# Softmax attention in a language-model tower: products with v in runs of two steps, three buffers of probabilities, products for maxima between the scores

## The chip, the core and the metric

The kernel runs on one core of a Trainium2 chip. The metric is the device time of one execution in microseconds (us). Five engines run their own instruction streams and meet at semaphores: TensorE (PE, with its weight loads shown apart as PEld), VectorE (DVE), ScalarE (ACT), GpSimd (POOL) and SyncE (SP, which issues DMAs here).

## The reference

Two layers of a small language model on 4 x 1024 tokens of width 192: an embedding, then softmax attention, an expert layer, a linear attention and a second expert layer. The change is in the first attention alone. It has 12 heads of width 16:

```python
qkv = jnp.einsum('bnhd,hde->bnhe', xh, W_qkv) + b_qkv
q, k, v = jnp.split(qkv, 3, axis=-1)
scale = jnp.asarray(f, x.dtype) ** 0.5
scores = jnp.einsum('bihd,bjhd->bhij', q, k) / scale
p = jax.nn.softmax(scores, axis=-1)
attn = jnp.einsum('bhij,bjhd->bihd', p, v)
```

## The kernel before

`softmax_attention` works on 12 groups, each one batch row and four heads (`GH`), with 1024 queries and keys. A group has 16 steps (`STEPS`): a step takes one half of the queries (512, `HALF`) and one block of 128 keys. Keys lie on the partitions of the scores, queries along the free dimension.

Each step does four things. `scores` (L749) makes the scores of its four heads, two heads (a pair) at a time, as products of bf16 parts of q and k (L763, L767); the row's maximum, which must be known before, enters as one more row of the product. Its two heads lie in the upper and lower half of the array's rows, so that two matmuls run side by side. ScalarE's `exps` (L677) reads the two banks of each pair and writes float32 probabilities to `probs`, which has two buffers, by the step's parity. `times_v` (L796) multiplies them with v: eight matmuls, four at a time in the array's four groups of 32 columns, accumulated over eight steps in PSUM bank `OUT`. And for a later group, `produce` (L771) makes four products q k for maxima, one PSUM bank each (L783), which VectorE's `maximum` (L622) reduces to a maximum per query (L625).

These products use a ring of three PSUM banks (`SLOTS`); turned outputs (L792) and turned maxima (L787) use it as well. The list `order` (L523) numbers all users of the ring; the i-th takes slot i mod 3, and waits on `ring_free` until what was three places earlier has been read. The products of a group run six steps (`AHEAD`) ahead of it, so the last six steps of the group before the last, and all 16 of the last, have none.

The order on TensorE is written out by hand at the end of the function (L852 to L861). For each step it issues the scores of the next step, two products for maxima, the product with v of this step, then the tail (a turned output or turned maxima, in three steps of 16) and the other two products for maxima. Scores of a step overwrite the banks of the step before, pair by pair, and wait on `exp_done` (L759). ScalarE waits on `pv_done` (L684) before it overwrites a buffer of probabilities. After every eight steps ScalarE copies the finished output (`copy_out`, L688), TensorE turns it, ScalarE takes it from the ring (`take_turned`, L692), VectorE makes reciprocals (L640) and GpSimd divides (L606). Turned maxima go to memory and back into `q_rest` by DMA (`load_max`, L535), ahead of the first scores of their group.

Ahead of the loop the first group's maxima are found in another way (`join`, L642), which writes a scratch that is never read, `unread` (L464).

Of the kernel before, what the change touches and what calls it, by code (L numbers as in the profile page):

```python
# [17 lines left out]
BF16 = mybir.dt.bfloat16  # L18
# [6 lines left out]
P = 128  # L25
# [7 lines left out]
TB = S // P  # L33
H, HD = 12, 16
GH = 4
# [394 lines left out]
def softmax_attention(nc, a, s):  # L430
# [10 lines left out]
    with ExitStack() as ctx:  # L441
        new_sem = s.semaphores

        def sb(name, shape, dt=F32):
            return ctx.enter_context(nc.sbuf_tensor("sa_" + name, shape, dt))

        ps, v_nat, attn = s.psum, s.v_nat, s.attn
        HALF = 512
        SLOTS = 3
        OUT = 4 + SLOTS  # L450
        STEPS = 2 * TB
# [1 line left out]
        IT = HALF // P  # L453
        q_main, q_rest, k_main, k_rest, loaded = s.q_main, s.q_rest, s.k_main, s.k_rest, s.loaded
        v_ext = sb("v_ext", [P, NG, TB, GH, W])
        probs = sb("probs", [P, 2, GH, HALF])
        out_t = sb("out_t", [P, 2, HALF])
        half_max = sb("half_max", [P, NG, GH, TB, 2])
        row_max = sb("row_max", [P, NG, GH, TB])
# [1 line left out]
        inv = sb("inv", [P, 2, IT, GH])  # L461
        turned = sb("turned", [P, 2, HALF])
        k_neg = sb("k_neg", [P, 2, GH // 2, HALF], BF16)
        unread = sb("unread", [P, 2, 2, HALF], BF16)  # L464
        count_up = sb("count_up", [P, P], I32)
        max_dram = nc.dram_tensor("max_rows_dram", [NG, GH * TB, P], BF16, kind="Internal").ap()

# [22 lines left out]
        def max_units(n, first, last):  # L490
            return [("max", n, k // (4 * TB) * 2 + k % 2, k // 4 % TB, k // 2 % 2) for k in range(first, last)]
# [10 lines left out]
        def split_units(n, st):  # L502

            if st < STEPS - AHEAD:
                return max_units(n + 1, (AHEAD + st) * PER, (AHEAD + st + 1) * PER) if n + 1 < GROUPS else []
            k = st - (STEPS - AHEAD)
            return max_units(n + 2, k * PER, (k + 1) * PER) if n + 2 < GROUPS else []

        def tail_units(n, st):

            tail = []
            if st == 1 and n > 0:
                tail.append(("out", n - 1, 1))
            if st == TB + 1:
                tail.append(("out", n, 0))
            if st == STEPS - AHEAD + 1 and n + 1 < GROUPS:
                tail.append(("rows", n + 1))
            if st == STEPS - 1 and n == GROUPS - 1:
                tail.append(("out", n, 1))
            return tail  # L520

        steps = [(n, st) for n in range(GROUPS) for st in range(STEPS)]
        order = [u for n, st in steps for u in split_units(n, st)[:2] + tail_units(n, st) + split_units(n, st)[2:]]  # L523
        place = {u: i for i, u in enumerate(order)}

        def turn(i):

            return (RING0 + i) % SLOTS, (RING0 + i) // SLOTS
# [146 lines left out]
        @block.scalar  # L675
        def _(act):
            def exps(n, st):  # L677
                b, g = divmod(n, NG)
                for pair in range(2):
                    act.wait_ge(scores_done[g], START + 2 * STEPS * b + 2 * st + pair + 1)  # L680
                    if pair == 0 and (n > 0 or st >= 2):

                        pn, pst = (n, st - 2) if st >= 2 else (n - 1, STEPS + st - 2)
                        act.wait_ge(pv_done[pn % NG], START + STEPS * (pn // NG) + pst + 1)  # L684
                    nc.scalar.activation(probs[:, st % 2, 2 * pair:2 * pair + 2, :], ps[:, 2 * pair:2 * pair + 2, :],  # L685
                                         ACT.Exp, scale=SCALE0).then_inc(exp_done[g], 1)

            def copy_out(n, half):  # L688
                act.wait_ge(pv_done[n % NG], START + STEPS * (n // NG) + TB * (half + 1))
                nc.scalar.copy(out_t[:, half, :], ps[:, OUT, :]).then_inc(out_copied[half], 1)  # L690

            def take_turned(n, half, r, k):  # L692

                act.wait_ge(ring_full[r], START + k + 1)
                if n > 0:
                    act.wait_ge(out_done, START + 2 * n + half - 1)
                nc.scalar.copy(turned[:, half, :], ps[:, 4 + r, :]).then_inc(ring_free[r], 1)

            def take_rows(n, r, k):

                act.wait_ge(ring_full[r], START + k + 1)
                if n >= NG:
                    act.wait_ge(max_stored[n % NG], START + 16 * (n // NG))
                nc.scalar.activation(max_rows[:, n % NG, :], ps[0:GH * TB, 4 + r, 0:P], ACT.Identity, scale=-1.0
                                     ).then_inc(ring_free[r], 1)

            def take_tail(n, st):
                for unit in tail_units(n, st):
                    (take_turned if unit[0] == "out" else take_rows)(*unit[1:], *turn(place[unit]))

            def difference_relu(i):

                act.wait_ge(differences, START + joins.index(i) + 1)
                if i >= 2:
                    act.wait_ge(joined, START + 2 * sum(j <= i - 2 for j in joins))
                bank = 4 * (i % 2)
                nc.scalar.activation(probs[:, i % 2, 0:2, :], ps[:, bank:bank + 2, :], ACT.Relu).then_inc(relus, 1)

            def negate(g):
                act.wait_ge(loaded[g], START + 16 * LOADS)  # L720
                for p in range(GH // 2):
                    nc.scalar.activation(k_neg[:, g, p, :], k_main[:, g, p, HALF:2 * HALF], ACT.Identity, scale=-1.0
                                         ).then_inc(negated, 1)

            negate(0)
            for i in range(len(before)):
                if i == PAIRS - 1:
                    negate(1)
                if i == ROWS:
                    act.wait_ge(rows_turned, START + 1)  # L730
                    nc.scalar.activation(max_rows[:, 0, :], ps[0:GH * TB, 4 * (i % 2), 0:P], ACT.Identity, scale=-1.0
                                         ).then_inc(rows_taken, 1)
                else:
                    difference_relu(i)
            act.wait_ge(joined, START + 2 * len(joins))
            for i, (n, st) in enumerate(steps):
                exps(n, st)
                if st == 0 and n > 0:
                    copy_out(n - 1, 1)
                if st == TB:  # L740
                    copy_out(n, 0)
                if i > 0:
                    take_tail(*steps[i - 1])
            copy_out(GROUPS - 1, 1)
            take_tail(*steps[-1])

        @block.tensor
        def _(pe):
# [47 lines left out]
            def times_v(n, st):  # L796
                b, g = divmod(n, NG)
                half, kt = st // TB, st % TB
                if st == 0:
                    pe.wait_ge(v_ready[g], START + b + 1)  # L800
                if kt == 0 and (n or half):

                    pe.wait_ge(out_copied[1 - half], START + n + half)
                pe.wait_ge(exp_done[g], START + 2 * STEPS * b + 2 * st + 2)
                for hd in range(GH):
                    last = nc.tensor.matmul(ps[hd * W:(hd + 1) * W, OUT, :], v_ext[:, g, kt, hd, :],  # L806
                                            probs[:, st % 2, hd, :], start=(kt == 0), stop=(kt == TB - 1))
                last.then_inc(pv_done[g], 1)

            def differences_of(i, n, p, qt):  # L810
# [38 lines left out]
            pe.wait_ge(ones_row, START + 2)  # L849
            for pair in range(2):  # L850
                scores(0, 0, pair)
            for i, (n, st) in enumerate(steps):  # L852
                split, following = split_units(n, st), steps[i + 1:i + 2]
                for pair in range(2):
                    for step in following:
                        scores(*step, pair)
                for unit in split[:2]:
                    produce(unit, *turn(place[unit]))
                times_v(n, st)
                for unit in tail_units(n, st) + split[2:]:  # L860
                    produce(unit, *turn(place[unit]))  # L861


def close_attention(nc, a, s):
# [1735 lines left out]
def tower(nc, a, out):  # L2600
    with ExitStack() as ctx:
# [34 lines left out]
        with (nc.sbuf_tensor("v_nat", [P, NT, D], F32) as s.v_nat,  # L2636
              nc.sbuf_tensor("q_main", [P, NG, GH // 2, S], BF16) as s.q_main,
              nc.sbuf_tensor("q_rest", [P, NG, GH // 2, S], BF16) as s.q_rest,
              nc.sbuf_tensor("k_main", [P, NG, GH // 2, S], BF16) as s.k_main,
              nc.sbuf_tensor("k_rest", [P, NG, GH // 2, S], BF16) as s.k_rest,  # L2640
              nc.sbuf_tensor("qk_split", [P, 2, 3, PARTS, CHUNK], BF16) as s.qk_split):
            sem.ahead(*ATTENTION)
            embed_and_project(nc, a, s)
            sem.ahead(*CLOSE)
            softmax_attention(nc, a, s)
# [107 lines left out]
```

## Time and profile before

| | |
|---|---|
| Median of 3 runs | 1558.49 us (1558.22 to 1560.69) |
| Profiled execution | 1556.77 us, span 1554.9 us |
| Mean granted TensorE clock | 0.951 |
| TensorE / VectorE / ScalarE / GpSimd busy | 89% / 65% / 48% / 23% of the span |
| Attention loop, first to last product with v | 129 to 615 us |

Times in the trace count from the first instruction. A row of a group names the line of the kernel, the engine, the operation and its output and input; "idle before" is the engine's idle time just ahead of it, and the arrow names what ended it. A line Lnnn is a line of the kernel as printed above. TensorE's instructions are pipelined, so their shown durations overlap; the distance of two starts is what to read. The step that is read closely below lies at 302 us, in the fifth group.

### The profile page before, as it was taken

Reading aid. Unit: us, or ns where it says so; the run is one execution under the profiler, and the core shown is the slowest. Engines: PE = TensorE matmul, PEld = TensorE weight load, DVE = VectorE, ACT = ScalarE, POOL = GpSimd, SP = SyncE. Lnnn points to the kernel's source line nnn. Section 1 sums busy time; section 2 is a strip of 40 time slices with the busy share of each in tenths; the row PEclk is TensorE's granted clock in tenths of the full one; section 3 lists DMA queues with packets and bytes.
Section 4 is the critical chain, followed back from the end, with each engine's and each line's share of the span. In section 5 each row is a group of like instructions: output and inputs, shape, how many; then the busy total and the mean of one; then the engine's idle time right before and its main releaser. Section 6 shows DMA issues by size and latency. Waiting matters only on the chain. (4 is left out here: it accounts for less than half of the span.)

```text
span 1554.9 us, 32258 instructions
## 1 busy us (share of the span) xinstructions
PE 1390.0 (89%) x11350; PEld 863.9 (56%) x11351; DVE 1003.2 (65%) x2358; ACT 744.0 (48%) x1150; POOL 359.8 (23%) x414
## 2 busy tenths in 40 slices
PE   4958999999999998847999859999888599999997
PEld 3612333333333322736999825767674379999974
DVE  6867999999999960773434367566535733444437
ACT  3667887888888888323333222222223323333321
POOL 6550000000000000003444360000001236666640
PEclk9988999999999999967999979999999799999999
DMA  3660111111111000902111130000005111111136
GB/s 91 195 172 4 42 42 42 42 43 42 43 34 37 15 2 18 278 31 64 43 44 47 38 104 2 11 12 12 22 21 129 65 31 58 56 58 58 56 85 205
DMA packets 67148, 93.00 MB, mean 60 GB/s; under 512 B 12213, under 2 KB 52312, under 8 KB 66024
## 3 DMA queue, kind: packets, MB, share of 16 engines
q1 hardware_dynamic: 54856, 66.67, 14.9%
q0 software_dynamic: 12192, 24.99, 5.7%
q8 instruction: 64, 1.05, 0.3%
q14 instruction: 36, 0.29, 0.1%
HBM read 61.82 MB, written 29.79 MB: 59 GB/s over the span
## 5 line engine op out<-in xcount | busy, mean ns | idle before, releaser
L625 DVE TENSOR_REDUCE sa_half_max<-psum 128x1 f32<-128x512 f32 x680 | 421.6, 682 | 22.5 <-PE psum L783 21.3
L685 ACT ACTIVATE sa_probs<-psum 128x1024 f32<-128x1024 f32 x384 | 372.1, 1021 | 80.8 <-PE psum L767 79.0
L806 PE MATMUL psum<-sa_probs,sa_v_ext 128*32 128x512 f32 x1536 | 205.4, 607 | 0.6 <-ACT sa_probs L685 0.6
L1631 DVE TENSOR_TENSOR ex_g<-ex_silu,psum 128x384 f32<-128x384 f32 (+1 forms) x110 | 65.9, 599 | 179.4 <-PE psum L1761 177.5
L1761 PE MATMUL psum<-ex_xt,ex_w_a 128*128 128x128 f32 x1476 | 180.6, 280 | 0.0
L1761 PEld LDWEIGHTS psum<-ex_xt,ex_w_a 128*128 128x128 f32 x1476 | 170.0, 193 | 7.0 <-issue 0.4
L763 PE MATMUL psum<-q_main,k_main 64*128 64x512 bf16 x768 | 150.0, 380 | 4.6 <-DVE sa_half_max L647 2.2
L1505 POOL DMA_INDIRECT ex_x<-x_tokens,ex_tokens x112 | 109.8, 981 | 178.4 <-PE psum L1738 157.6
L767 PE MATMUL psum<-q_rest,k_rest 33*128 33x512 bf16 x768 | 149.9, 380 | 0.0
L783 PE MATMUL psum<-k_main,q_main 64*128 64x512 bf16 x680 | 148.8, 385 | 0.0
L1596 ACT ACTIVATE ex_silu<-psum 128x384 f32<-128x384 f32 (+1 forms) x110 | 58.2, 529 | 186.2 <-PE psum L1761 185.9
L783 PEld LDWEIGHTS psum<-k_main,q_main 64*128 64x128 bf16 x680 | 48.7, 93 | 175.2 <-DVE sa_half_max L625 138.7
L1771 PE MATMUL psum<-w_e_down,ex_g 128*128 x738 | 138.4, 327 | 1.7 <-DVE ex_g L1631 1.7
L606 POOL TENSOR_TENSOR attn<-sa_turned,sa_inv 128x256 f32<-128x256 f32 x24 | 14.9, 622 | 491.3 <-DVE sa_inv L640 491.3
L1518 POOL DMA_INDIRECT y_rows<-ex_y,ex_to_rows x110 | 111.2, 1011 | 39.7 <-issue 25.9
L1771 PEld LDWEIGHTS psum<-w_e_down,ex_g 128*128 128x128 f32 x738 | 117.4, 190 | 2.1 <-issue 2.1
L1752 PE MATMUL psum<-ex_xt,ex_w_b 64*128 64x128 f32 x1476 | 100.0, 284 | 1.4 <-ACT ex_xt L1590 1.4
L1752 PEld LDWEIGHTS psum<-ex_xt,ex_w_b 64*128 64x128 f32 x1476 | 89.1, 192 | 14.1 <-issue 11.7
L1647 DVE COPY ex_w_a<-w_e_up_a 128x768 f32 (+1 forms) x112 | 68.1, 608 | 26.2 <-issue 25.9
L1602 ACT COPY ex_w_b<-w_e_up_b 128x384 f32 (+1 forms) x112 | 61.6, 550 | 33.6 <-issue 32.9
L1249 POOL TENSOR_TENSOR sh_work<-sh_work 128x512 f32<-128x512 f32 x6 | 11.1, 1851 | 282.8 <-ACT sh_work L1309 272.3
L763 PEld LDWEIGHTS psum<-q_main,k_main 64*128 64x128 bf16 x768 | 39.0, 96 | 49.4 <-ACT sa_probs L685 24.8
(311 smaller groups left out, 2021.1 us busy)
## 6 DMA issues: line engine op xcount, KB each, us to landing
attn<-y_rows SPq DMA_DIRECT2D x24, 384.0 KB, 4.2
qk_parts<-qk_split SPq DMA_DIRECT2D x16, 384.0 KB, 3.1
q_main<-qk_parts SPq DMA_DIRECT2D x96, 64.0 KB, 2.2
k_main<-qk_parts SPq DMA_DIRECT2D x96, 64.0 KB, 2.2
qk_parts<-qk_split SPq DMA_DIRECT2D x16, 192.0 KB, 3.8
q_rest<-qk_parts SPq DMA_DIRECT2D x48, 64.0 KB, 2.2
k_rest<-qk_parts SPq DMA_DIRECT2D x48, 64.0 KB, 2.2
w_e_down<-e_down SPq DMA_DIRECT2D x1, 3072.0 KB, 33.4
```

What stands on the lines that cost most here:

```text
L625: nc.vector.tensor_reduce(half_max[:, n % NG, hd, qt, half:half + 1], ps[:, 4 + r, :], AX.X, ALU.max).then_inc(ring_free[r], 1)
L685: nc.scalar.activation(probs[:, st % 2, 2 * pair:2 * pair + 2, :], ps[:, 2 * pair:2 * pair + 2, :], ACT.Exp, scale=SCALE0).then_inc(exp_do ...
L763: nc.tensor.matmul(ps[:, 2 * pair + odd, :], k_main[rows, g, pair, keys], q_main[rows, g, pair, queries], start=True, stop=False)
L767: last = nc.tensor.matmul(ps[:, 2 * pair + odd, :], k_rest[rows, g, pair, keys], q_rest[rows, g, pair, queries], start=False, stop=True)
L783: last = nc.tensor.matmul(ps[:, 4 + r, :], q_main[rows, g, hd // 2, qt * P:(qt + 1) * P], k_main[rows, g, hd // 2, half * 512:(half + 1) * ...
L806: last = nc.tensor.matmul(ps[hd * W:(hd + 1) * W, OUT, :], v_ext[:, g, kt, hd, :], probs[:, st % 2, hd, :], start=(kt == 0), stop=(kt == T ...
L1505: pool.indirect_dma_start(out=x[:, u, :], out_offset=None, in_=x_tokens, in_offset=bass.IndirectOffsetOnAxis(ap=tokens[:, 2 * buf + u:2 * ...
L1518: pool.indirect_dma_start(out=y_rows, out_offset=bass.IndirectOffsetOnAxis(ap=to_rows[:, u:u + 1], axis=0), in_=y[:, u, :], in_offset=None ...
L1647: nc.vector.tensor_copy(w_a[:, u], up_a[:, :, bass.ds(e, 1), :].rearrange("p w o f -> p w (o f)")).then_inc(w_a_done, 1)
L1752: last = nc.tensor.matmul(ps[:, bank + u, cols], w_b[rows_of, u, cols], xt[rows_of, u, v, :], start=(c == 0), stop=False, skip_group_check ...
L1761: last = nc.tensor.matmul(ps[:, bank + u, c * P:(c + 1) * P], w_a[:, u, v, c * P:(c + 1) * P], xt[:, u, v, :], start=False, stop=True, ski ...
L1771: last = nc.tensor.matmul(ps[:, PS_Y + u, 0:D], g[:, u, c * P:(c + 1) * P], w.down(u, c), start=(c == 0), stop=(c == FC - 1))
```

## The change

TensorE's order is now written by pairs of steps. Of the eight products for maxima of a pair, seven are issued ahead of the products with v, spread between the scores, and one behind them. The products with v of both steps follow one another without anything between. The scores of the second step and of the step after it are issued ahead of that run. The tail of both steps stands behind the run. `order`, which numbers the ring, follows the same sequence. The ring still has three slots. `probs` has three buffers, and a step waits for the product with v three steps back. `unread` lies in the third buffer.

```diff
-        probs = sb("probs", [P, 2, GH, HALF])
+        PROBS = 3
+        probs = sb("probs", [P, PROBS, GH, HALF])
...
-        unread = sb("unread", [P, 2, 2, HALF], BF16)
+        unread = probs[:, 2, 0:2, :].rearrange("p h c -> p (h c)").bitcast(BF16).rearrange(
+            "p (u o c) -> p u o c", u=2, o=2)
...
+        def buffer(n, st):
+
+            return (n * STEPS + st) % PROBS
+
+        def pair_units(n, st):
+
+            units = split_units(n, st) + split_units(n, st + 1)
+            return units[:-1] if units else [], units[-1:]
+
         steps = [(n, st) for n in range(GROUPS) for st in range(STEPS)]
-        order = [u for n, st in steps for u in split_units(n, st)[:2] + tail_units(n, st) + split_units(n, st)[2:]]
+        order = [u for n, st in steps[::2]
+                 for u in pair_units(n, st)[0] + tail_units(n, st) + tail_units(n, st + 1) + pair_units(n, st)[1]]
...
-                    if pair == 0 and (n > 0 or st >= 2):
-
-                        pn, pst = (n, st - 2) if st >= 2 else (n - 1, STEPS + st - 2)
+                    if pair == 0 and (n > 0 or st >= PROBS):
+
+                        pn, pst = (n, st - PROBS) if st >= PROBS else (n - 1, STEPS + st - PROBS)
                         act.wait_ge(pv_done[pn % NG], START + STEPS * (pn // NG) + pst + 1)
-                    nc.scalar.activation(probs[:, st % 2, 2 * pair:2 * pair + 2, :], ps[:, 2 * pair:2 * pair + 2, :],
+                    nc.scalar.activation(probs[:, buffer(n, st), 2 * pair:2 * pair + 2, :], ps[:, 2 * pair:2 * pair + 2, :],
...
-            for i, (n, st) in enumerate(steps):
-                split, following = split_units(n, st), steps[i + 1:i + 2]
-                for pair in range(2):
-                    for step in following:
-                        scores(*step, pair)
-                for unit in split[:2]:
+            def maxima(units):
+                for unit in units:
                     produce(unit, *turn(place[unit]))
+
+            for i, (n, st) in list(enumerate(steps))[::2]:
+                ahead, behind = pair_units(n, st)
+                maxima(ahead[0:1])
+                scores(n, st + 1, 0)
+                maxima(ahead[1:2])
+                scores(n, st + 1, 1)
+                maxima(ahead[2:4])
+                for step in steps[i + 2:i + 3]:
+                    scores(*step, 0)
+                maxima(ahead[4:5])
+                for step in steps[i + 2:i + 3]:
+                    scores(*step, 1)
+                maxima(ahead[5:7])
                 times_v(n, st)
-                for unit in tail_units(n, st) + split[2:]:
-                    produce(unit, *turn(place[unit]))
+                times_v(n, st + 1)
+                maxima(tail_units(n, st) + tail_units(n, st + 1) + behind)
```

TensorE around one product with v in the middle of a group, before. L783 is a product for maxima, L806 one with v, L763 and L767 are scores; the bracket names the semaphores that a row waits on.

```order
L767 MATMUL psum<-q_rest,k_rest 128x512 x2
L783 MATMUL psum<-k_main,q_main 128x512 [waits sa_ring_free1]
L783 MATMUL psum<-k_main,q_main 128x512 [waits sa_ring_free2]
L806 MATMUL psum<-sa_probs,sa_v_ext 32x512 [waits sa_exp_done1]
L806 MATMUL psum<-sa_probs,sa_v_ext 32x512 x3
L783 MATMUL psum<-k_main,q_main 128x512 [waits sa_ring_free0]
L783 MATMUL psum<-k_main,q_main 128x512 [waits sa_ring_free1]
L763 MATMUL psum<-q_main,k_main 128x512 [waits sa_exp_done1]
```

The same place in the changed kernel, where L795 is the product for maxima, L818 the one with v, L775 and L779 are scores.

```order
L779 MATMUL psum<-q_rest,k_rest 128x512 x2
L795 MATMUL psum<-k_main,q_main 128x512 [waits sa_ring_free2]
L795 MATMUL psum<-k_main,q_main 128x512 [waits sa_ring_free0]
L818 MATMUL psum<-sa_probs,sa_v_ext 32x512 [waits sa_exp_done1]
L818 MATMUL psum<-sa_probs,sa_v_ext 32x512 x3
L818 MATMUL psum<-sa_probs,sa_v_ext 32x512 [waits sa_exp_done1]
L818 MATMUL psum<-sa_probs,sa_v_ext 32x512 x3
L795 MATMUL psum<-k_main,q_main 128x512 [waits sa_ring_free1]
L795 MATMUL psum<-k_main,q_main 128x512 [waits sa_ring_free2]
L775 MATMUL psum<-q_main,k_main 128x512 [waits sa_exp_done1]
```

Two products with v now follow one another. The first product for maxima behind them is the last of this pair of steps, the second the first of the next pair.

TensorE near the end of the loop, before, in a step without products for maxima.

```order
L763 MATMUL psum<-q_main,k_main 128x512 [waits sa_exp_done2]
L763 MATMUL psum<-q_main,k_main 128x512
L767 MATMUL psum<-q_rest,k_rest 128x512 x2
L806 MATMUL psum<-sa_probs,sa_v_ext 32x512 [waits sa_exp_done2]
L806 MATMUL psum<-sa_probs,sa_v_ext 32x512 x3
```

And after, where a pair of steps ends.

```order
L775 MATMUL psum<-q_main,k_main 128x512 [waits sa_exp_done1]
L775 MATMUL psum<-q_main,k_main 128x512
L779 MATMUL psum<-q_rest,k_rest 128x512 x2
L818 MATMUL psum<-sa_probs,sa_v_ext 32x512 [waits sa_exp_done1]
L818 MATMUL psum<-sa_probs,sa_v_ext 32x512 x3
L818 MATMUL psum<-sa_probs,sa_v_ext 32x512 [waits sa_exp_done1]
L818 MATMUL psum<-sa_probs,sa_v_ext 32x512 x3
```

The scores ahead of the run are those of the step after the pair; before, each product with v had scores of the next step ahead of it.

## Rows read from the trace of the kernel before

**Rows 1.** Windows: busy time of each engine, middle and end of the loop.

```profile
core 0: us, PE busy (x) PEld busy (x) DVE busy (x) ACT busy (x) POOL busy (x), PEclk, DMA share, GB/s
...
200.00:500.00 300.00, 300.00 (x2388) 93.86 (x2384) 289.53 (x487) 241.94 (x270) 13.20 (x22) 1.00 0.15 39
569.00:614.40 45.40, 43.93 (x344) 9.06 (x340) 1.70 (x6) 42.59 (x47) 1.86 (x3) 1.00 0.01 1
```

**Rows 2.** Waits, 200 to 500 us: who for whom, us in total, times, longest.

```profile
PEld psum L783 <- DVE sa_half_max L625: 94.3, 202, 0.8
ACT sa_probs L685 <- PE psum L767: 52.3, 103, 0.8
```

**Rows 3.** Timeline of one step, 301.8 us on: start, duration, instruction.

```profile
301.87 0.39 PE L783 MATMUL psum<-k_main,q_main 64*128 64x512 bf16 x2
...
302.09 0.38 PE L763 MATMUL psum<-q_main,k_main 64*128 64x512 bf16 x2
...
302.31 0.38 PE L767 MATMUL psum<-q_rest,k_rest 33*128 33x512 bf16 x2
...
302.73 1.94 ACT L685 ACTIVATE sa_probs<-psum 128x1024 f32<-128x1024 f32 x2 [0.55 <-PE psum L767]
...
302.96 0.46 PE L783 MATMUL psum<-k_main,q_main 64*128 64x512 bf16 x2
303.04 0.09 PEld L783 LDWEIGHTS psum<-k_main,q_main 64*128 64x128 bf16 x1 [0.19 <-DVE sa_half_max L625]
...
303.36 1.06 PE L806 MATMUL psum<-sa_probs,sa_v_ext 128*32 128x512 f32 x8
...
304.35 0.39 PE L783 MATMUL psum<-k_main,q_main 64*128 64x512 bf16 x2
```

**Rows 4.** Timeline of VectorE in that step, in two windows.

```profile
302.29 0.69 DVE L625 TENSOR_REDUCE sa_half_max<-psum 128x1 f32<-128x512 f32 x1
...
302.29 2.48 DVE L625 TENSOR_REDUCE sa_half_max<-psum 128x1 f32<-128x512 f32 x4
```

**Rows 5.** Timeline of TensorE, 304 us on: the second four matmuls with v.

```profile
303.81 0.61 PE L806 MATMUL psum<-sa_probs,sa_v_ext 128*32 128x512 f32 x4
```

**Rows 6.** Timeline of a step with a turned output, 546 to 549 us.

```profile
546.04 1.07 PE L806 MATMUL psum<-sa_probs,sa_v_ext 128*32 128x512 f32 x8
...
547.04 0.66 PE L792 MATMUL psum<-ident,sa_out_t 128*128 128x128 f32 x4
...
547.63 0.39 PE L783 MATMUL psum<-k_main,q_main 64*128 64x512 bf16 x2
...
549.12 1.06 PE L806 MATMUL psum<-sa_probs,sa_v_ext 128*32 128x512 f32 x8
```

**Rows 7.** The page's groups of instructions: reductions and products with v.

```profile
L625 DVE TENSOR_REDUCE sa_half_max<-psum 128x1 f32<-128x512 f32 x680 | 421.6, 682 | 22.5 <-PE psum L783 21.3
...
L806 PE MATMUL psum<-sa_probs,sa_v_ext 128*32 128x512 f32 x1536 | 205.4, 607 | 0.6 <-ACT sa_probs L685 0.6
```

**Rows 8.** Timeline near the end of the loop, 606 to 611 us.

```profile
606.01 1.94 ACT L685 ACTIVATE sa_probs<-psum 128x1024 f32<-128x1024 f32 x2
606.57 1.07 PE L806 MATMUL psum<-sa_probs,sa_v_ext 128*32 128x512 f32 x8
...
607.56 0.39 PE L763 MATMUL psum<-q_main,k_main 64*128 64x512 bf16 x2
607.79 0.38 PE L767 MATMUL psum<-q_rest,k_rest 33*128 33x512 bf16 x2
608.00 0.10 PEld L763 LDWEIGHTS psum<-q_main,k_main 64*128 64x128 bf16 x2 [0.32 <-ACT sa_probs L685]
...
608.21 1.02 ACT L685 ACTIVATE sa_probs<-psum 128x1024 f32<-128x1024 f32 x1 [0.27 <-PE psum L767]
608.23 0.38 PE L767 MATMUL psum<-q_rest,k_rest 33*128 33x512 bf16 x2
608.54 0.16 PEld L806 LDWEIGHTS psum<-sa_probs,sa_v_ext 128*32 128x32 f32 x8 [0.43 <-issue]
...
610.75 1.06 PE L806 MATMUL psum<-sa_probs,sa_v_ext 128*32 128x512 f32 x8
```

More of the change, by code:

```diff
@@ L806, in times_v @@
                     last = nc.tensor.matmul(ps[hd * W:(hd + 1) * W, OUT, :], v_ext[:, g, kt, hd, :],
-                                            probs[:, st % 2, hd, :], start=(kt == 0), stop=(kt == TB - 1))
+                                            probs[:, buffer(n, st), hd, :], start=(kt == 0), stop=(kt == TB - 1))
                 last.then_inc(pv_done[g], 1)
```

## Prediction

> **What bounds the kernel now.** I read the windows by stage first [rows 1]. From 200 to 500 us, the middle of the attention loop, TensorE is shown busy throughout at a granted clock of 1.00, VectorE 97% (289.53 of 300 us), ScalarE 81%. Those shares don't say which engine is the limit, so I went on to the groups and waits of that stretch [rows 2]: the maxima's products (L783) wait 94.3 us for VectorE's reductions (L625), and the exps wait 52.3 us for scores. VectorE's own idle time is 3%. Then one step, instruction by instruction [rows 3, 4, 5]. I call the four products for maxima of a step a0 to a3, S a product of scores of one pair of heads, V the product with v.
>
> Per step TensorE does a0, a1, V, a2, a3, S, S. The four S slots and the maxima take 0.22 us each (302.09, 302.31, and 302.96 three slots later) [rows 3]. The weights of a1 load at 303.04, when the reduction that started at 302.29 and lasts 0.69 has ended (302.98) [rows 3, 4]: the ring has three slots, and a1 goes where the a2 of the step before was. So there is a closed loop: a2 starts, its reduction starts 0.42 later (301.87 to 302.29), takes 0.69, a1 starts 0.06 after it, V 0.32 after a1 (303.04 to 303.36), the next a2 0.99 after that (304.35) [rows 3, 4]. Sum: 0.42 + 0.69 + 0.06 + 0.32 + 0.99 = 2.48; the step in the rows is 304.35 - 301.87 = 2.48, and over a whole group 2.49. The loop, and neither engine's own work, sets the step: VectorE's four reductions, back to back, would take 4 x 0.60 = 2.40 (four end 2.48 after the first starts, one lasts 0.68: 1.80 for three) [rows 4, 7].
>
> The loop can be tested on the steps with a turned output: four transposes stand between V and a2, from 547.04 to 547.63, and the distance of two V is there 549.12 - 546.04 = 3.08, that is 2.49 + 0.59 [rows 6]. It holds.
>
> **The change part by part.** There are 680 products for maxima, so 170 of the 192 steps (1536 matmuls of V, 8 per step) have four, and 85 pairs of steps have eight [rows 7]. By the new order TensorE does per pair a0, S, a1, S, a2, a3, S, a4, S, a5, a6, V, V, a7. The ring keeps three slots, so a6 waits for the reduction of a3 and a7 for that of a4.
>
> What it saves: one of two runs of V. Entering a run costs 0.32 where a slot within the scores costs 0.22, and leaving it 0.54 (0.99 less the 0.45 from 303.36 to 303.81) where the second four matmuls follow after 0.45 [rows 3, 5]: 0.10 + 0.09 = 0.19 us per pair. TensorE would then need 12 slots x 0.22 + 0.10 + 0.99 + 0.91 = 4.64 per pair, VectorE 8 x 0.60 = 4.80, against 4.98 now. In the Trainium skill, TensorEngine Tiling (Array Packing), section Key Properties, a change of tiling mode drains the engine; the 0.32 and 0.54 agree. If that rule decided, the pair would go to VectorE's floor, which is the first rival below.
>
> What it costs: a run of two V lasts 0.99 + 2 x 0.45 = 1.89 to the next product, and no product for maxima is made in it. The loop is now: a7 starts; its reduction starts 0.42 later; a0, a1, a2 and a3 must be reduced after it, in order, 4 x 0.60 = 2.40 from start to start; the reduction of a3 takes 0.69; a6 starts 0.06 later, the run 0.32 later, the next a7 1.89 later. 0.42 + 2.40 + 0.69 + 0.06 + 0.32 + 1.89 = 5.78 us per pair. Before it was 4.98, so 0.80 more. In other words: when a6 can be issued, VectorE has a4, a5 and a6 to do, 1.8 us, and a7 reaches it 0.06 + 0.32 + 1.89 + 0.42 = 2.7 us later. VectorE stands idle about 0.9 to 1.0 us in each pair. a0 to a3 come in time: a0 has the other row half than a7 and goes with it; a3, the latest, may go when a0 is reduced, 1.8 after a7, and is needed at 2.8.
>
> 85 x 0.80 = 68 us.
>
> The 22 steps behind the last maxima (569 to 614 us [rows 1]) have no ring to wait for. There a pair now takes 610.75 - 606.57 = 4.18 [rows 8]. After: S starts at 0, its second half 0.23 later, the exp 0.42 after that (607.56, 607.79, 608.21), the second exp 0.92 later (1.94 for two less 1.02), ends after 1.02; then the S that needs it (0.05), its second half 0.22, the run 0.31 later (608.23 to 608.54), 1.89 for the run [rows 8]. 0.23 + 0.42 + 0.92 + 1.02 + 0.05 + 0.22 + 0.31 + 1.89 = 5.06, 0.88 more. Before, V of one step lay beside the next exp; now ScalarE runs dry near the end of each run. Eleven pairs, the last of which ends as before: 10 x 0.88 = 9 us.
>
> At no cost, with what covers it: the third buffer (the exps' wait for V three steps back is over before the scores they need exist; two buffers would stop the exps during a run); the moved scratch of the joins, which is written ahead of the loop only; the turned outputs and maxima, which stand between the run and a7 as they stood between V and a2 (0.59 each, before and after) [rows 6]. ScalarE's copy of the finished output falls 0.2 us after the run and is over (0.6) when the first scores can be read at 0.9. SP's loads of the maxima have one and a half pairs, 7.7 us, where they had three steps, 7.5; if that cover went, the first scores of a group would wait. VectorE's combination of maxima may now stand among the five reductions that count: 0.1 x 11 = 1 us, left out of the sum and inside the range.
>
> Sum: 68 + 9 = 77. The profiled execution took 1556.8 us (span 1554.9), so 1634; the median of the runs shown is 1.7 above that execution, so **1635 us**.
>
> **The rivals.** One: the ring doesn't hold the products up, and the pair falls to VectorE's floor. It decides if the three reductions left at a6 last as long as the run; 1.8 against 2.7 speaks against it, and that VectorE is 97% busy [rows 1] speaks for a gain in anything that keeps it fed. It gives 85 x (4.80 - 4.98) = -15, with the steps at the end +9: 1552, faster. Chance 0.05.
>
> Two: the loop of the ring is looser than I think and the loop through ScalarE is the limit. From a7: S at 0.22, its second half 0.44, exp 0.86, second exp 1.78, done 2.80, last S 2.86, second half 3.08, a5 and a6 3.30, run 3.62, a7 at 5.51 [rows 3, 4]. That is 0.27 less: 85 x 0.53 + 9 = 54, 1612. It is near, since a6 would be 0.26 earlier; for it speaks that the exps already wait 52.3 us [rows 2]. Chance 0.10.
>
> Three: a run of two costs what two runs cost, with another entry (0.10) and exit (0.09) between them: 85 x 0.99 + 10 x 1.07 = 95, 1653. Within V the second four follow at 0.45 [rows 5], and the second V differs from them in its buffer and a wait already met. Chance 0.06.
>
> Four: the gaps bring the granted clock down in the loop. It stood at 1.00 through the end steps [rows 1], where TensorE waits for ScalarE 0.3 to 0.6 us per step [rows 8], as long as it would now per pair. At half clock the run alone adds 1.9 us per pair, some 160 us in all. Chance 0.02.
>
> **How the numbers follow.** The forecast has 0.77. Its own range is 1622 to 1650: each of the six terms is good to 0.02 or so, 0.15 in the loop, 13 us. With the second and most of the third rival the range is 1612 to 1652, which leaves out the faster one, the clock and the outer edges. A measurement of this kernel can tell some 0.2%, 3 us, from no change. Faster by more than that: 0.05, the first rival. Within it: 0.02, for mixtures of the first rival's gain and the end's loss. Slower: 0.93.
>
> **What would show it.** In the loop two runs of V 5.8 us apart from start to start, sixteen matmuls each, VectorE's share down from 97% to about 83% (8 x 0.60 of 5.78), with a wait of some 0.9 us for one product for maxima per pair; weights of a6 that load 0.06 after a reduction ends. A pair of 5.5 with weights that wait for the exps would show the second rival, 6.0 with a gap between the two V the third, 4.8 the first. At the end pairs of 5.1, with ScalarE waiting for scores. I am wrong if a7 turns out not to be the product VectorE waits for, or if the run is shorter than 1.89.

## The result, and the profile after

The changed kernel takes 1629.92 us (median of 4 runs) where the one before takes 1558.36: a ratio of 1.0455, 95% interval 1.0433 to 1.0478, slower by 71.6 us. Forecast were 1635 us, with a range of 1612 to 1652. The profiled execution has a span of 1624.7 us, against 1554.9 before: 69.8 more. From the first to the last product with v it is 553.7 us, against 485.3: the loop has nearly all of it.

The windows of the same two stages, the middle of the loop and the steps without products for maxima (which now come later), in the changed kernel (columns as in [rows 1]):

```profile
200.00:500.00 300.00, 285.40 (x2086) 88.41 (x2087) 249.06 (x425) 207.11 (x235) 11.38 (x19) 1.00 0.12 33
...
634.00:684.00 50.00, 41.07 (x326) 10.17 (x317) 0.51 (x2) 38.35 (x44) 1.24 (x2) 1.00 0.01 1
```

In the middle of the loop VectorE is down from 97% to 83%, ScalarE from 81% to 69%, and each does 13% fewer instructions in the same time (425 against 487, 235 against 270). The clock stays at 1.00. The waits of the middle of the loop:

```profile
PEld psum L795 <- DVE sa_half_max L637: 65.0, 188, 0.5
DVE sa_half_max L637 <- PE psum L795: 50.2, 50, 1.4
ACT sa_probs L697 <- PE psum L779: 41.1, 38, 2.0
```

What is new is the second line: VectorE waits 50 times for a product for maxima, 1.0 us each, about once per pair. The same wait in the kernel before:

```profile
DVE sa_half_max L625 <- PE psum L783: 9.7, 22, 0.6
```

In the page's groups the idle time ahead of the reductions went from 22.5 us [rows 7] to 89.2, 67 more, and all of it ends with a product for maxima:

```profile
L637 DVE TENSOR_REDUCE sa_half_max<-psum 128x1 f32<-128x512 f32 x680 | 415.4, 680 | 89.2 <-PE psum L795 89.2
...
L818 PE MATMUL psum<-sa_probs,sa_v_ext 128*32 128x512 f32 x1536 | 184.9, 599 | 0.6 <-ACT sa_probs L697 0.6
```

One pair of steps in order of time, from one run of products with v to the next:

```profile
337.60 1.92 PE L818 MATMUL psum<-sa_probs,sa_v_ext 128*32 128x512 f32 x16
338.05 0.13 PEld L818 LDWEIGHTS psum<-sa_probs,sa_v_ext 128*32 128x32 f32 x4 [0.30 <-issue]
338.48 0.13 PEld L818 LDWEIGHTS psum<-sa_probs,sa_v_ext 128*32 128x32 f32 x4 [0.30 <-issue]
...
339.45 0.39 PE L795 MATMUL psum<-k_main,q_main 64*128 64x512 bf16 x2
...
339.88 4.87 DVE L637 TENSOR_REDUCE sa_half_max<-psum 128x1 f32<-128x512 f32 x8 [0.86 <-PE psum L795]
...
341.22 0.09 PEld L795 LDWEIGHTS psum<-k_main,q_main 64*128 64x128 bf16 x1 [0.51 <-DVE sa_half_max L637]
...
342.31 0.10 PEld L775 LDWEIGHTS psum<-q_main,k_main 64*128 64x128 bf16 x2 [0.40 <-ACT sa_probs L697]
...
343.01 0.09 PEld L795 LDWEIGHTS psum<-k_main,q_main 64*128 64x128 bf16 x1 [0.37 <-DVE sa_half_max L637]
...
343.33 1.92 PE L818 MATMUL psum<-sa_probs,sa_v_ext 128*32 128x512 f32 x16
```

The loop of the prediction can be read off. a7 starts at 339.45, its reduction 0.43 later at 339.88, ahead of which VectorE stood idle 0.86. Eight reductions follow without a gap; five of them, to the end of that of a3 at 342.97 (339.88 + 4 x 0.60 + 0.69), bring the weights of a6 at 343.01. The run follows 0.32 later (343.33), and the product behind such a run 1.85 after its start (337.60 to 339.45). These terms add up to the pair: 0.43 + 3.09 + 0.04 + 0.32 + 1.85 = 5.73. From run to run it is 343.33 - 337.60 = 5.73 us too; in the kernel before two steps took 4.98. The wait of 0.40 at 342.31, for an exp, comes ahead of the wait for VectorE and is not the last.

The end, where no product for maxima is left, one pair:

```profile
661.86 3.77 ACT L697 ACTIVATE sa_probs<-psum 128x1024 f32<-128x1024 f32 x4 [1.26 <-PE psum L779]
...
664.39 1.93 PE L818 MATMUL psum<-sa_probs,sa_v_ext 128*32 128x512 f32 x16
...
666.90 3.77 ACT L697 ACTIVATE sa_probs<-psum 128x1024 f32<-128x1024 f32 x4
...
668.89 0.10 PEld L775 LDWEIGHTS psum<-q_main,k_main 64*128 64x128 bf16 x2 [0.80 <-ACT sa_probs L697]
...
669.43 1.93 PE L818 MATMUL psum<-sa_probs,sa_v_ext 128*32 128x512 f32 x16
```

A pair takes 5.04 (664.39 to 669.43), against 4.18 [rows 8]. ScalarE has 3.77 us of exps in it; ahead of those at 661.86 it waited 1.26 for scores, and ahead of those at 666.90 a copy of a finished output fell into the same gap.

### The profile page after: what moved, and what is told of

Read it like the earlier page. It is cut to its first block and busy times, and to the rows that moved or that the text cites. A ratio compares the mean times of both kernels' runs of the same rounds, so it can differ in the third digit from the quotient of the medians.

```text
span 1624.7 us, 32257 instructions
## 1 busy us (share of the span) xinstructions
PE 1428.1 (88%) x11350; PEld 876.5 (54%) x11351; DVE 997.6 (61%) x2358; ACT 737.1 (45%) x1150; POOL 359.1 (22%) x414
## 5 line engine op out<-in xcount | busy, mean ns | idle before, releaser
L637 DVE TENSOR_REDUCE sa_half_max<-psum 128x1 f32<-128x512 f32 x680 | 415.4, 680 | 89.2 <-PE psum L795 89.2
L697 ACT ACTIVATE sa_probs<-psum 128x1024 f32<-128x1024 f32 x384 | 362.4, 1029 | 83.3 <-PE psum L779 80.2
L795 PE MATMUL psum<-k_main,q_main 64*128 64x512 bf16 x680 | 219.1, 385 | 17.4 <-DVE sa_half_max L637 17.4
L775 PE MATMUL psum<-q_main,k_main 64*128 64x512 bf16 x768 | 170.4, 384 | 20.2 <-ACT sa_probs L697 11.1
L818 PE MATMUL psum<-sa_probs,sa_v_ext 128*32 128x512 f32 x1536 | 184.9, 599 | 0.6 <-ACT sa_probs L697 0.6
L779 PE MATMUL psum<-q_rest,k_rest 33*128 33x512 bf16 x768 | 168.6, 381 | 0.0
L795 PEld LDWEIGHTS psum<-k_main,q_main 64*128 64x128 bf16 x680 | 56.3, 94 | 187.8 <-DVE sa_half_max L637 108.8
L775 PEld LDWEIGHTS psum<-q_main,k_main 64*128 64x128 bf16 x768 | 44.0, 94 | 83.0 <-ACT sa_probs L697 61.6
L818 PEld LDWEIGHTS psum<-sa_probs,sa_v_ext 128*32 128x32 f32 x1536 | 40.1, 109 | 82.3 <-issue 65.8
```

The source lines that it names most:

```text
L637: nc.vector.tensor_reduce(half_max[:, n % NG, hd, qt, half:half + 1], ps[:, 4 + r, :], AX.X, ALU.max).then_inc(ring_free[r], 1)
L697: nc.scalar.activation(probs[:, buffer(n, st), 2 * pair:2 * pair + 2, :], ps[:, 2 * pair:2 * pair + 2, :], ACT.Exp, scale=SCALE0).then_inc ...
L775: nc.tensor.matmul(ps[:, 2 * pair + odd, :], k_main[rows, g, pair, keys], q_main[rows, g, pair, queries], start=True, stop=False)
L779: last = nc.tensor.matmul(ps[:, 2 * pair + odd, :], k_rest[rows, g, pair, keys], q_rest[rows, g, pair, queries], start=False, stop=True)
L795: last = nc.tensor.matmul(ps[:, 4 + r, :], q_main[rows, g, hd // 2, qt * P:(qt + 1) * P], k_main[rows, g, hd // 2, half * 512:(half + 1) * ...
```

## Experiments

Times are medians on the chip, with the ratio to the kernel before run beside them where they were timed in rounds. Pairs of steps are read as the distance from run to run in the trace, in the middle of a group.

**The buffers alone.** The order of before, with three buffers of probabilities and the scratch in the third.

```diff
-        probs = sb("probs", [P, 2, GH, HALF])
+        PROBS = 3
+        probs = sb("probs", [P, PROBS, GH, HALF])
...
-        unread = sb("unread", [P, 2, 2, HALF], BF16)
+        unread = probs[:, 2, 0:2, :].rearrange("p h c -> p (h c)").bitcast(BF16).rearrange(
+            "p (u o c) -> p u o c", u=2, o=2)
...
```

The buffer's number and the wait of `exps` follow, as in the change. TensorE's order stays.

> The order of before, with three buffers of probabilities and the scratch in the third. Ring theory (the time was lost because a run of two products with v stands in a closed loop with five reductions and a ring of three slots): nothing of the loop is touched, a step stays at 2.49 us, 1558 us within 3. Rival (the third buffer, by its place in memory or its other wait, is part of the loss): some share of the 71 us shows here, 1565 or more.

1556.47 us, ratio 0.9991 (0.9982 to 1.0001). The buffers cost nothing that these runs can tell.

**Runs of one.** The changed kernel, one line moved.

```diff
-                maxima(ahead[2:4])
+                maxima(ahead[2:3])
+                times_v(n, st)
+                maxima(ahead[3:4])
...
                 maxima(ahead[5:7])
-                times_v(n, st)
                 times_v(n, st + 1)
```

> The changed kernel with one line moved: the first step's product with v stands between the third and fourth product for maxima of the pair, so there are again two runs of one; three buffers and maxima between the scores stay. Ring theory: each half of the pair is again the loop of 2.48 us with one reduction, a pair takes 4.98, the end steps 4.2 per pair, 1558 us within 5. Rival (products for maxima between the scores break up scores that ran side by side, and that costs): the pair stays well over 5, 1580 or more.

1558.67 us, ratio 1.0002 (0.9991 to 1.0012). The whole loss is gone, with the products for maxima still between the scores. TensorE's rows in this kernel:

```profile
304.98 1.06 PE L818 MATMUL psum<-sa_probs,sa_v_ext 128*32 128x512 f32 x8
305.98 0.39 PE L795 MATMUL psum<-k_main,q_main 64*128 64x512 bf16 x2
306.21 0.38 PE L775 MATMUL psum<-q_main,k_main 64*128 64x512 bf16 x2
306.42 0.38 PE L779 MATMUL psum<-q_rest,k_rest 33*128 33x512 bf16 x2
306.64 0.38 PE L795 MATMUL psum<-k_main,q_main 64*128 64x512 bf16 x1
306.64 0.59 PE L775 MATMUL psum<-q_main,k_main 64*128 64x512 bf16 x2
...
307.48 1.06 PE L818 MATMUL psum<-sa_probs,sa_v_ext 128*32 128x512 f32 x8
```

The step is 2.50 (304.98 to 307.48). At 306.64 a single product for maxima starts together with the first of two matmuls of scores, which uses the other half of the array's rows; the scores behind it move on by half a pair. So a single product takes half a slot there, as it does beside another product for maxima, and the interleaving gives no slot away.

**All eight ahead.** The changed kernel, with the eighth product for maxima ahead of the run as well.

```diff
-            return units[:-1] if units else [], units[-1:]
+            return units, []
...
-                maxima(ahead[5:7])
+                maxima(ahead[5:8])
```

> The changed kernel with all eight products for maxima ahead of the run of two, none behind. Ring theory: the last one before the run now waits for the fifth reduction, the first one behind the run belongs to the next pair, and between them there are five reductions as before: 5.73 to 5.80 us per pair, 1630 us, at most 6 more. Rival (VectorE starves because too few reductions are left when the run starts, and one more ahead of it would fill 0.60 of the gap): 85 x 0.60 = 51 less, 1579.

1630.07 us, ratio 1.0462 (1.0446 to 1.0478), the pair 5.73. One more product ahead of the run didn't fill VectorE's gap: it has to wait for its slot, and holds the run up (404.27 below). What counts is how many reductions lie between the first product behind a run and the last one ahead of the next, and the ring sets that at eight less three. The weights of the last product ahead of the run, and VectorE, which now waits at two places of a pair:

```profile
404.27 0.09 PEld L795 LDWEIGHTS psum<-k_main,q_main 64*128 64x128 bf16 x1 [0.37 <-DVE sa_half_max L637]
...
404.43 1.89 DVE L637 TENSOR_REDUCE sa_half_max<-psum 128x1 f32<-128x512 f32 x3 [0.22 <-PE psum L795]
406.87 1.29 DVE L637 TENSOR_REDUCE sa_half_max<-psum 128x1 f32<-128x512 f32 x2 [0.55 <-PE psum L795]
```

**Runs of one at the end.** The changed kernel, with runs of one in the steps that have no products for maxima.

```diff
                 maxima(ahead[2:4])
+                if not ahead:
+                    times_v(n, st)
...
-                times_v(n, st)
+                if ahead:
+                    times_v(n, st)
                 times_v(n, st + 1)
```

> The changed kernel, with runs of one in the 22 steps at the end that have no products for maxima, and runs of two elsewhere. By the prediction's working the end lost 0.85 us per pair because ScalarE runs dry behind a run of two: 10 pairs give back 8 to 9, 1621 us. Rival (the end's steps are slower by the third buffer or by the other order of the scores): nothing back, 1630.

1620.36 us, ratio 1.0401 (1.0387 to 1.0416): 9.6 less than the changed kernel by the medians. The first and the last product with v of the 22 steps, in this kernel:

```profile
632.57 1.07 PE L818 MATMUL psum<-sa_probs,sa_v_ext 128*32 128x512 f32 x8
...
677.65 1.06 PE L818 MATMUL psum<-sa_probs,sa_v_ext 128*32 128x512 f32 x8 [0.60 <-ACT sa_probs L697]
```

From start to start that is 45.1 us, as in the kernel before (569.31 to 614.38), where the changed kernel takes 51.2 (633.37 to 684.59). So the end's share is 6.2 us, and all of it comes back; the rest of the 9.6 doesn't lie in the end. The 85 pairs keep their loss.

**Shorter reductions.** The changed kernel, VectorE reading half of the columns, so that half of the keys is left out of the maxima.

```diff
-                nc.vector.tensor_reduce(half_max[:, n % NG, hd, qt, half:half + 1], ps[:, 4 + r, :], AX.X,
+                nc.vector.tensor_reduce(half_max[:, n % NG, hd, qt, half:half + 1], ps[:, 4 + r, 0:HALF // 2], AX.X,
```

> The changed kernel, where VectorE's reductions read only 256 of the 512 columns, so half of the keys is left out of the maxima. Ring theory with the prediction's second loop: five reductions of about 0.35 leave the ring's loop at some 4.5 us, and the loop through the scores and exps, 0.27 shorter than the ring's, takes over: 5.46 per pair, 85 x 0.27 = 23 less, 1607 us. Rival A (there is no second loop near): the pair falls to what TensorE needs, 4.6, about 1535. Rival B (reductions are not in the loop): 1630.

1607.39 us, ratio 1.0320 (1.0303 to 1.0337), the pair 401.48 - 396.00 = 5.48. The ring's loop no longer sets the pair, and a second one lies right behind it:

```profile
396.00 1.92 PE L818 MATMUL psum<-sa_probs,sa_v_ext 128*32 128x512 f32 x16
...
398.73 3.77 ACT L697 ACTIVATE sa_probs<-psum 128x1024 f32<-128x1024 f32 x4
...
399.81 0.10 PEld L775 LDWEIGHTS psum<-q_main,k_main 64*128 64x128 bf16 x2 [0.62 <-ACT sa_probs L697]
...
400.72 0.10 PEld L775 LDWEIGHTS psum<-q_main,k_main 64*128 64x128 bf16 x2 [0.59 <-ACT sa_probs L697]
...
401.48 1.92 PE L818 MATMUL psum<-sa_probs,sa_v_ext 128*32 128x512 f32 x16
```

TensorE's last wait ahead of the run is now for the exps, 0.59 at 400.72. No reduction stands in that second loop. So in this order a run of two loses also with reductions of 0.42 us in place of 0.68: 5.48 is still more than 4.98.

**A ring of two slots, in the kernel before.**

```diff
-        SLOTS = 3
+        SLOTS = 2
```

> The kernel before, with two slots in the ring instead of three. Ring theory: the product ahead of the run of one now waits for the second reduction behind the last run, not the first, so one reduction more, 0.60, stands in the loop of each of the 170 steps with maxima: 3.08 us a step, 102 more, 1660 us. Rival (the step before is bound by VectorE's or TensorE's own work and the ring only seems to matter): no change to 20 more.

1658.41 us in one run, some 100 us above the kernel before, whose runs beside it lie within 4 us of each other; the step is 3.09 (397.97 to 401.06). TensorE's rows in this kernel, two products with v, and VectorE's between them:

```profile
397.97 1.07 PE L806 MATMUL psum<-sa_probs,sa_v_ext 128*32 128x512 f32 x8
398.97 0.39 PE L783 MATMUL psum<-k_main,q_main 64*128 64x512 bf16 x2
...
400.74 0.39 PE L783 MATMUL psum<-k_main,q_main 64*128 64x512 bf16 x1 [0.21 <-DVE sa_half_max L625]
401.06 1.06 PE L806 MATMUL psum<-sa_probs,sa_v_ext 128*32 128x512 f32 x8
...
399.39 2.48 DVE L625 TENSOR_REDUCE sa_half_max<-psum 128x1 f32<-128x512 f32 x4 [0.60 <-PE psum L783]
```

VectorE waits 0.60 here for the product behind V. One slot less is one reduction more in the loop of a step: 2.49 became 3.09. So the kernel before was set by the same loop, with one reduction in it. In the changed order the number of slots was not varied.

**The run of two without the interleaving.**

```diff
-                maxima(ahead[0:1])
                 scores(n, st + 1, 0)
-                maxima(ahead[1:2])
                 scores(n, st + 1, 1)
-                maxima(ahead[2:4])
+                maxima(ahead[0:4])
                 for step in steps[i + 2:i + 3]:
                     scores(*step, 0)
-                maxima(ahead[4:5])
-                for step in steps[i + 2:i + 3]:
                     scores(*step, 1)
-                maxima(ahead[5:7])
+                maxima(ahead[4:7])
```

> The changed kernel with runs of two, but the products for maxima no longer between the scores: both pairs of scores of a step, then four products for maxima, both pairs of the next step, three, the run, one. Ring theory: the first product of a pair comes 0.66 later, after four slots of scores, VectorE starts the reductions that count about 0.27 later, 6.0 us per pair, 85 x 0.27 = 23 more, 1653 us. Rival (products between the scores cost side-by-side scores): faster than 1630.

1657.27 us, ratio 1.0636 (1.0618 to 1.0654), the pair 6.04. VectorE in this kernel:

```profile
403.64 0.69 DVE L637 TENSOR_REDUCE sa_half_max<-psum 128x1 f32<-128x512 f32 x1 [0.86 <-PE psum L795]
404.54 3.68 DVE L637 TENSOR_REDUCE sa_half_max<-psum 128x1 f32<-128x512 f32 x6 [0.21 <-PE psum L795]
```

To the 0.86 behind the run comes a second wait of 0.21 for the first product behind the scores, so that the second reduction starts 0.90 after the first instead of 0.60; that is the pair's 0.31. With the run of two, the interleaving gives 27 us back; with runs of one (above) it gives nothing.

## Why the prediction was right, and where it was off

The direction, the place and the mechanism were right; three sizes were off: the run, the end and the start. By its steps:

*The loop of the kernel before*, 2.48 with one reduction. Shown by the ring of two slots, where a second reduction in the loop added 0.60 to each of the steps.

*The loop of a pair*, 5.78 with five reductions. The pair is 5.73, and it goes back to two steps of 2.50 when the run is split and nothing else is changed. The term that was mis-sized is the run: forecast were 0.99 + 2 x 0.45 = 1.89, and the next product starts 1.85 after it (337.60 to 339.45). The second half of that run, which is the second product with v, and the second half of that:

```profile
338.48 1.04 PE L818 MATMUL psum<-sa_probs,sa_v_ext 128*32 128x512 f32 x8
...
338.91 0.61 PE L818 MATMUL psum<-sa_probs,sa_v_ext 128*32 128x512 f32 x4
```

The quarters of the run start at 337.60, 338.05 (the weights for the third load there), 338.48 and 338.91: 0.45, then 0.43 and 0.43 apart, not 0.45. The rest of the 0.05 is rounding of the five other terms. It makes 85 x 0.05 = 4 us. A run shorter than 1.89 was named among the signs of being wrong; it is that by 0.04, and the loop stays the same.

*The end*, 5.06 per pair and 9 us. The pair is 5.04, but the end costs 6.2 us and not 9. The forecast counted ten pairs that lose and a last one that ends as before. Nine lose, 0.74 to 0.86 each; from the last run but one to the last it is only 2.83 (680.09 to 682.92 below), where two steps took 4.18 (608.54 to 612.72 in the kernel before), as only one step's scores are left to be made between them.

*At no cost.* The buffers: shown, 1556.47 us. The copy of the finished output and the loads of the maxima: no wait for them shows among those of the loop. The turned outputs and maxima were said to add 0.59 each, before and after. For outputs it is 0.59 before and 0.59 or 0.69 after, for turned maxima it was 0.39 before and is 0.22 after, as distances of products with v show: the sum of the three per group is less than 0.1 below the one before, about 1 us in all. The ten pairs with 0.69 are those in which VectorE's combination of the maxima stands among the five reductions that count:

```profile
348.00 0.18 DVE L645 TENSOR_TENSOR sa_row_max<-sa_half_max 128x32 f32<-128x32 f32 x1
```

The prediction named that, with 0.1 x 11, and left it out of its sum.

*The rivals.* The first, VectorE's floor, fell: with VectorE 83% busy nothing near 4.80 is seen. The second, the loop through ScalarE, was not what set the time, but it exists and was priced well: 5.51 forecast with a run of 1.89, 5.48 measured once the reductions were halved. The third, a price between two V, fell: the second V starts 0.43 behind the second quarter of the first, as the quarters within a V do. The clock stayed at 1.00.

The Trainium skill, TensorEngine Tiling (Array Packing), Key Properties, states that a change of tiling mode drains TensorE. The rows of both kernels agree with that: 0.32 into the run, where a slot within the scores takes 0.22, and 0.54 out of it, where the quarters follow at 0.43 to 0.45. That the differences are the drain itself is not shown. Half of these changes were saved, and TensorE got time for which it had no use.

Added up, from the starts of products with v, in the kernel before (L806) and the changed one (L818):

```profile
129.07 1.93 PE L806 MATMUL psum<-sa_probs,sa_v_ext 128*32 128x512 f32 x8
...
569.31 1.07 PE L806 MATMUL psum<-sa_probs,sa_v_ext 128*32 128x512 f32 x8
...
614.38 1.07 PE L806 MATMUL psum<-sa_probs,sa_v_ext 128*32 128x512 f32 x8 [0.60 <-ACT sa_probs L685]
...
130.91 1.92 PE L818 MATMUL psum<-sa_probs,sa_v_ext 128*32 128x512 f32 x16
...
633.37 1.92 PE L818 MATMUL psum<-sa_probs,sa_v_ext 128*32 128x512 f32 x16
...
680.09 1.93 PE L818 MATMUL psum<-sa_probs,sa_v_ext 128*32 128x512 f32 x16
...
682.92 1.06 PE L818 MATMUL psum<-sa_probs,sa_v_ext 128*32 128x512 f32 x8
...
684.59 1.07 PE L818 MATMUL psum<-sa_probs,sa_v_ext 128*32 128x512 f32 x8 [0.60 <-ACT sa_probs L697]
```

The 170 steps with products for maxima take 502.5 us (130.91 to 633.37) against 440.2 (129.07 to 569.31): 62.2 more, where 68 were forecast. 85 x (5.73 - 4.98) = 64; the first step of the kernel before took 3.83 us (129.07 to 132.90) instead of 2.49, at a granted clock of 0.69 from 129 to 134 us, where the changed kernel has 1.00 from its first product with v on; that takes 1.3 off, and the tails take off under 1. The end adds 6.2. The first product with v comes 1.8 later, which the forecast had not in its sum. What follows the loop is 0.4 shorter in this execution. 62.2 + 6.2 + 1.8 - 0.4 = 69.8, the difference of the spans. The forecast's 77 was 5 too high against the medians' 71.6. Without the start, which it left out, it would have been nearer 7; that this offset a part of the error is luck, the loop is not.

## What to carry to other kernels

When a producer and a consumer share a ring of few buffers and the producer has a long other job, look for the closed loop: from the first product behind the job, through as many consumptions as the products between two jobs exceed the slots, to the last product ahead of the next job. Grouping the long jobs saves their set-up but adds to the loop every consumption of the grouped products; here one job per four products has one reduction in the loop, two jobs per eight have five. Ask, before saving time on an engine that looks full, what each wait of its neighbours would do; an engine shown busy throughout may still have been set by the loop.

## What the runs showed of the hardware

Two things had not been expected. In a run of two, the quarters follow at 0.43 us after the first 0.45, so the longer run is a little cheaper per product. And a single product of 64 rows starts in the same slot as half of a pair of score products on the other rows (306.64 twice, in the kernel with runs of one), so a product placed between scores that themselves run two by two cost no more there than beside another of its own kind.
